# Row normalisation on ScalarE, and the first MLP products as three f32r passes instead of one f32 product

### Which function is being tuned?

```python
def _layer(x, wqkv, qs, ksc, wo, lg, lb, w1, b1, w2, b2):
    h = shift_token(x)                 # half of each row comes from the row before
    q, k, v = jnp.split(h @ wqkv, 3, axis=-1)      # 128 -> 3 x 512, 8 heads of 64
    q, k = l2norm(q) * qs, l2norm(k) * ksc
    q, k = rotary_xpos(q, k)
    o = local_attention(q, k, v)       # windows of 64, each sees itself and the one before
    x = x + o @ wo
    h = shift_token(x)
    h = (h - mu) / jnp.sqrt(var + 1e-05) * lg + lb
    h = h @ w1 + b1                    # 128 -> 2 x 341: the first MLP products
    a, g = jnp.split(h, 2, axis=-1)
    return x + (a * gelu(g)) @ w2 + b2
```

### What does the change do?

The rows that VectorE normalised behind the tiles of the fill and in the middle stage are normalised by ScalarE, as `scale * x + bias` with a table `shiftA` of `-mean * rstd`. Each first MLP product becomes three f32r passes: the weights of a layer are split once for a half into `w1_hi` (ScalarE) and `w1_lo` (GpSimd), without the DMA for each unit, and the rows `h2T` are split in each unit by a ScalarE copy and a VectorE subtraction that reads V's bank. The ScalarE copy stands ahead of the first exponentials instead of behind them, and VectorE's addition into `Y` at this tile stands directly behind its split. To set the weights of the second layer the loop of each half is cut in two. The mask is stored for one pair of heads and read four times over.

```diff
-            with eng.Fori(2, UNITS - 1) as i:
+            with eng.Fori(2, SEQS + 2) as i:
+                body(i, True, True, True)
+            after.get(SEQS + 1, nothing)()
+            with eng.Fori(SEQS + 2, UNITS - 1) as i:
                 body(i, True, True, True)
...
# middle stage, ScalarE (attention) and VectorE
                     nc.scalar.copy(qpT, ps[:, 4, :]).then_inc(eqT, 1)
+                    act.wait_ge(shiftA_set, 2)
+                    scaled_rows(act, j, ay)
...
+        def shifts(lo):
+            nc.vector.scalar_tensor_tensor(shiftA[:, lo:], meanA[:, lo:], -1.0, rstdA[:, lo:], ALU.mult, ALU.mult).then_inc(shiftA_set, 1)
+        def scaled_rows(act, j, done):
+            for n in range(TILES):
+                nc.scalar.activation(tile_of(Y, j, n), tile_of(X, j, n), ACT.Identity, bias=col_of(shiftA, j, n),
+                                     scale=col_of(rstdA, j, n)).then_inc(done, 1)
...
-                    rows(X, j, rstdA, lambda n: tile_of(Y, j, n), ay)
...
# SyncE
-                        sp.dma_start(w1[:, :], w1all[:, bass.ds(layer, 1), :]).then_inc(w1_in, 16)
...
# TensorE
-                    nc.tensor.matmul(bank[0:rows, :], w1[:, h * HID + off:h * HID + off + rows], h2T[:, :],
-                                     start=True, stop=True).then_inc(w1_ready, 1)
+                    cut = slice(h * HID + off, h * HID + off + rows)
+                    nc.tensor.matmul(bank[0:rows, :], w1_hi[:, cut], h2T_hi[:, :], start=True, stop=False)
+                    nc.tensor.matmul(bank[0:rows, :], w1_lo[:, cut], h2T_hi[:, :], start=False, stop=False)
+                    nc.tensor.matmul(bank[0:rows, :], w1_hi[:, cut], h2T_lo[:, :], start=False, stop=True).then_inc(w1_ready, 1)
...
-                                nc.tensor.matmul(bS[h][toks, :], eyeb[head, head], mask[head, 1 if s == 2 and w == 0 else 0, :],
+                                nc.tensor.matmul(bS[h][toks, :], eyeb[head, head], mask[head, 1 if s == 2 and w == 0 else 0, :].unsqueeze(1).to_broadcast([DH, PAIRS, P]),
...
                     if s == 1 and U2:
-                        pe.wait_ge(h2T_evac, unit - 1)
-                        pe.wait_ge(w1_in, 16 * (unit - 1))
+                        pe.wait_ge(w1_hi_set, w1_set[0])
+                        pe.wait_ge(w1_lo_set, w1_set[0])
+                        pe.wait_ge(h2T_done, unit - 1)
...
# ScalarE
+                    if s == 1 and U2:
+                        act.wait_ge(h2T_ready, unit - 1)
+                        nc.scalar.copy(h2T_hi[:, :], bV).then_inc(h2T_evac, 1)
                     if qs:
                         exponentials(0)
-                    if s == 1 and U2:
-                        act.wait_ge(h2T_ready, unit - 1)
-                        nc.scalar.copy(h2T[:, :], bV).then_inc(h2T_evac, 1)
...
+                    if f == 0 and isinstance(i, int) and i == 1:
+                        for j in range(3 + s, 4 + s if s < 3 else SEQS):
+                            first_rows(0, j)
+                    elif f == 1 and isinstance(i, int) and i < 2 and TILES * i + s + 1 < SEQS:
+                        first_rows(1, TILES * i + s + 1)
+            def first_rows(f, j):
+                act.wait_ge(shiftA_set, 1 if f == 0 else 3)
+                scaled_rows(act, j, a_ln)
+                act.wait_ge(a_ln, TILES * (SEQS * f + j + 1))
+                act.sem_inc(y_final, 1)
+            def mlp_weights(f, layer):
+                if f == 0 and layer == 0:
+                    act.wait_ge(tables_set, SETS)
+                wait(act, w1_ready, 6 * (UNITS * f + SEQS * layer))
+                nc.scalar.copy(w1_hi[:, :], w1all[:, layer, :]).then_inc(w1_hi_set, 1)
...
# VectorE
+                    def projected():
+                        dve.wait_ge(wo_ready, gP)
+                        nc.vector.tensor_tensor(yt(i - 1, s), bM[:, 0:D], yt(i - 1, s), ALU.add).then_inc(x1_done, 1)
...
                         if s == 1 or drain == 0:
                             pT_copy(1)
+                    if s == 1 and U2:
+                        dve.wait_ge(h2T_evac, unit - 1)
+                        nc.vector.tensor_tensor(h2T_lo[:, :], bV, h2T_hi[:, :].bitcast(F32), ALU.subtract).then_inc(h2T_done, 1)
+                    if s == 1 and U1 and U2:
+                        projected()
...
-                    if U1:
-                        dve.wait_ge(wo_ready, gP)
-                        nc.vector.tensor_tensor(yt(i - 1, s), bM[:, 0:D], yt(i - 1, s), ALU.add).then_inc(x1_done, 1)
+                    if U1 and not (s == 1 and U2):
+                        projected()
...
-                elif f == 0:
-                    for j in range(3 + s, 4 + s if s < 3 else SEQS):
-                        first_rows(f, j)
-                elif TILES * i + s + 1 < SEQS:
-                    first_rows(f, TILES * i + s + 1)
+                        shifts(lo)
...
-            def first_rows(f, j):
-                rows(X, j, rstdA, lambda n: tile_of(Y, j, n), a_ln)
-                dve.wait_ge(a_ln, TILES * (SEQS * f + j + 1))
-                dve.sem_inc(y_final, 1)
...
# GpSimd
+            def mlp_weights(f, layer):
+                pool.wait_ge(w1_hi_set, DEPTH * f + layer + 1)
+                nc.gpsimd.tensor_tensor(w1_lo[:, :], w1all[:, layer, :], w1_hi[:, :].bitcast(F32), ALU.subtract).then_inc(w1_lo_set, 1)
```

More of the change, by code:

```diff
@@ L47 @@
 FIRST, TABLES, HIDDEN, LATE = 2, 2, 2, 3
-ZEROS, SETS = 8, 3 + 7 * DEPTH
-EARLY_SETS = 3 + 6
+ZEROS, SETS = 8, 2 + 7 * DEPTH
+EARLY_SETS = 2 + 6
 AH, ADH, AF = 16, 8, 512
@@ L88, in constants @@
     seen = (a <= c) & (c <= a + WINDOW)
-    mask = np.zeros((P, 2, 2, P), f)
-    mask[:, :, :, :] = np.where(seen, 0.0, MASKED)[:, None, None, :]
-    mask[:, 1, :, :] += np.where(c < WINDOW, MASKED, 0.0)[:, None, :]
+    mask = np.zeros((P, 2, P), f)
+    mask[:, :, :] = np.where(seen, 0.0, MASKED)[:, None, :]
+    mask[:, 1, :] += np.where(c < WINDOW, MASKED, 0.0)
     hm = np.arange(P) // ADH
@@ L140, in build @@
         w1all = sb("w1all", [P, DEPTH, 2 * HID])
-        w1 = sb("w1", [P, 2 * HID])
+        w1_hi = sb("w1_hi", [P, 2 * HID], F32R)
+        w1_lo = sb("w1_lo", [P, 2 * HID], F32R)
         w2 = sb("w2", [P, DEPTH, 3, D])
         ropeL = sb("ropeL", [P, DEPTH, TILES, 2, 2, DH])
-        mask = sb("mask", [P, 2, 4 * P], BF16)
+        mask = sb("mask", [P, 2, P], BF16)
         cols = sb("cols", [P, COLUMNS])
@@ L182, in build @@
         hn = sb("hn", [P, TILES, D])
-        h2T = sb("h2T", [P, N])
+        h2T_hi = sb("h2T_hi", [P, N], F32R)
+        h2T_lo = sb("h2T_lo", [P, N], F32R)
         ff = sb("ff", [P, N])
@@ L202, in build @@
         rope = tables[:, 0:4 * TILES * DH].rearrange("p (a b c d) -> p a b c d", a=2, b=TILES, c=2)
-        mask32 = tables[:, 4 * TILES * DH:].rearrange("p (a n) -> p a n", a=2)
+        mask32 = tables[:, 4 * TILES * DH:4 * TILES * DH + 2 * P].rearrange("p (a n) -> p a n", a=2)
         wqkv_in = Y[:, SEQS * TILES:, :].rearrange("p t d -> p (t d)")[:, 0:3 * INNER * DEPTH].rearrange("p (l n) -> p l n", l=DEPTH)
@@ L213, in build @@
         rstdA = sb("rstdA", [P, SEQS * TILES])
+        shiftA = sb("shiftA", [P, SEQS * TILES])
         rstdB = sb("rstdB", [P, SEQS * TILES])
@@ L218, in build @@
         nA = sq[:, N:2 * N].rearrange("p (t d) -> p t d", t=TILES)
-        n1T = h2T
+        n1T = oT[:, :, :].rearrange("p c n -> p (c n)")
         qkA = t1[:, :, :, :].rearrange("p a h d -> p (a h d)").rearrange("p (t c) -> p t c", t=TILES)
@@ L249, in build @@
         hn_ready, h2T_ready, h2T_evac = sem("hn_ready"), sem("h2T_ready"), sem("h2T_evac")
-        w1_in, w1_ready, g_done, yT_done = sem("w1_in"), sem("w1_ready"), sem("g_done"), sem("yT_done")
+        w1_hi_set, w1_lo_set, h2T_done = sem("w1_hi_set"), sem("w1_lo_set"), sem("h2T_done")
+        w1_ready, g_done, yT_done = sem("w1_ready"), sem("g_done"), sem("yT_done")
         b2_added, w2_ready, ff_evac = sem("b2_added"), sem("w2_ready"), sem("ff_evac")
-        a_ln = sem("a_ln")
+        a_ln, shiftA_set = sem("a_ln"), sem("shiftA_set")
         ax1, astat, achain, an1, ay, aqk, abd, aden_done, aatt, aadd, an2, aout, ares, afin = (
@@ L430, in mlp @@
                         wait(pe, egelu, AFC * (k - 1) + c + 1)
-                        nc.tensor.matmul(ps[:, 1 + c, :], wa1[:, c * P:(c + 1) * P], n1T[:, :], start=True, stop=True).then_inc(pw1, 1)
+                        nc.tensor.matmul(ps[:, 1 + c, :], wa1[:, c * P:(c + 1) * P], n1T, start=True, stop=True).then_inc(pw1, 1)
                 if nxt:
@@ L454, in rows_out @@
                 act.wait_ge(ready, count)
-                nc.scalar.activation(n1T[:, :], ps[:, 0, :], ACT.Identity, bias=ab[:, :], scale=ag[:, :]).then_inc(done, 1)
+                nc.scalar.activation(n1T, ps[:, 0, :], ACT.Identity, bias=ab[:, :], scale=ag[:, :]).then_inc(done, 1)
             def attention(j, cur, nxt, prev):
@@ L570, in middle_dve @@
             attention_in(0)
+            shifts(0)
```

(33 more changed lines are left out.)

### What did one profiled run look like?

One profiled execution on the slowest core, in us unless ns is written; L12 is line 12 of the kernel. 1 busy time (PEld: TensorE's weight loads), 2 busy tenths in 40 slices (PEclk: granted clock), 3 DMA queues, 4 the chain that ended last, 5 costly groups with the idle time before them and its releaser, 6 DMA issues.

```text
span 1603.5 us, 43441 instructions
## 1 busy us (share of the span) xinstructions
PE 1421.4 (89%) x15128; PEld 1100.3 (69%) x15128; DVE 1151.1 (72%) x2384; ACT 1130.5 (70%) x3498; POOL 955.6 (60%) x838
## 2 busy tenths in 40 slices
PE   3679999999999999976879578999999999999996
PEld 2567777777777777754847356777777777777773
DVE  6897777777777777755744698777777777777762
ACT  2558888888888888841234266888888888888872
POOL 3556777777777777740000256777777777777762
PEclk8789999999999999988989789999999999999998
DMA  5110111111111111110000111111111111111111
GB/s 207 24 43 21 45 45 45 44 44 43 45 45 45 45 45 45 40 38 1 0 1 0 29 25 47 46 45 45 45 45 45 45 45 45 45 45 43 37 33 68
DMA packets 94277, 67.46 MB, mean 42 GB/s; under 512 B 73232, under 2 KB 73360, under 8 KB 94096
## 3 DMA queue, kind: packets, MB, share of 16 engines
q1 hardware_dynamic: 93018, 66.47, 16.1%
q10 hardware_dynamic: 1206, 0.29, 0.1%
HBM read 7.34 MB, written 2.10 MB: 6 GB/s over the span
## 4 chain that ended last, share of the span: by engine, by line
PE 35%; DVE 8%; ACT 8%; issue 4%; POOL 1%; DMA 0%; SPq 0%; DVEq 0%; POOLq 0%; ACTq 0%
PE ps L698 6%; PE ps L686 6%; ACT pr L929 5%; PE ps L712 3%; PE ps L723 3%; PE ps L778 3%; PE ps L705 3%; PE ps L835 2%; PE ps L431 2%; PE ps L440 2%; PE ps L808 2%; DVE nmax L1104 2%; DVE Y L347 1%; DVE ss L1098 1%; PE ps L383 1%
## 5 line engine op out<-in xcount | busy, mean ns | idle before, releaser
L1278 POOL TENSOR_TENSOR rot<-t,rot 128x512 f32<-128x512 f32 x256 | 327.6, 1280 | 186.8 <-DVE rot L1065 186.8
L1287 POOL TENSOR_TENSOR rot<-rot,rn 128x1024 f32<-128x1024 f32 x128 | 244.6, 1911 | 289.1 <-DVE rn L1084 282.4
L929 ACT ACTIVATE pr<-ps,nmax 128x128 f32<-128x128 f32 x1024 | 361.7, 378 | 75.4 <-DVE nmax L1104 75.4
L1305 POOL TENSOR_TENSOR pr<-pr,rs 128x512 f32<-128x512 f32 x256 | 261.9, 1044 | 87.0 <-DVE rs L1149 87.0
L1062 DVE TENSOR_TENSOR t<-ps,ropeL 128x512 f32<-128x512 f32 x256 | 175.4, 685 | 78.6 <-ACT sq L936 72.3
L698 PE MATMUL ps<-wqkv_hi,hT_hi 128*128 (+1 forms) x384 | 201.4, 524 | 26.5 <-DVE rot L1065 15.1
L929 ACT ACTIVATION_READ_ACCUMULATOR pr<-ps,nmax 128x1 f32 x1024 | 222.5, 217 | 0.0
L686 PE MATMUL ps<-h2T,w 128*128 128x512 f32 (+1 forms) x384 | 203.7, 632 | 7.2 <-ACT h2T L972 6.6
L1104 DVE TENSOR_REDUCE nmax<-ps 128x8 f32<-128x1024 f32 x128 | 156.3, 1221 | 40.3 <-PE ps L778 36.6
L835 PE MATMUL ps<-pT,Vm 128*64 128x64 f32 x2048 | 138.4, 233 | 47.0 <-DVE pT L1089 43.1
L1065 DVE TENSOR_TENSOR rot<-ps,ropeL 128x512 f32<-128x512 f32 x256 | 174.3, 681 | 0.0
(11 more groups left out here) (150 smaller groups left out, 2865.2 us busy)
## 6 DMA issues: line engine op xcount, KB each, us to landing
Vm<-Vs SPq DMA_DIRECT2D x224, 128.0 KB, 2.4
w<-w1all SPq DMA_DIRECT2D x32, 341.0 KB, 2.6
yst<-Y SPq DMA_DIRECT2D x32, 128.0 KB
h<-Y SPq DMA_DIRECT2D x30, 128.0 KB
yst<-Y SPq DMA_DIRECT2D x32, 112.0 KB
h<-Y SPq DMA_DIRECT2D x32, 112.0 KB
out<-X SPq DMA_DIRECT2D x8, 256.0 KB, 2.1
Y<-in_wqkv SPq DMA_DIRECT2D x2, 768.0 KB, 7.9
```

The source lines that it names most:

```text
L929: e = nc.scalar.activation(pr[:, ts % 2, b, :], bS[h][:, pair * P:(pair + 1) * P], ACT.Exp, bias=nmax[:, 4 * h + pair:4 * h + pair + 1], a ...
L1278: nc.gpsimd.tensor_tensor(rot[:, s, n, :], t1[:, n, :, :].rearrange("p h d -> p (h d)"), rot[:, s, n, :], ALU.add).then_inc(added[n], 1)
L1287: nc.gpsimd.tensor_tensor(both, both, rn[:, tn // 2, (tn % 2) * 2 * HEADS:(tn % 2 + 1) * 2 * HEADS] .unsqueeze(2).to_broadcast([P, 2 * HEA ...
L1305: nc.gpsimd.tensor_tensor(p4, p4, rs[:, 4 * b:4 * b + 4].unsqueeze(2).to_broadcast([P, 4, P]), ALU.mult).then_inc(pn_done, 1)
```

### What were the times without the change?

| | |
|---|---|
| time, median of 3 runs | 1605.23 us (1603.79 to 1606.14) |
| the profiled execution: its time, its span | 1605.38 us, 1603.5 us |
| TensorE matmuls (PE) busy | 1421.4 us, 89% |
| VectorE (DVE) busy | 1151.1 us, 72% |
| ScalarE (ACT) busy | 1130.5 us, 70% |
| GpSimd (POOL) busy | 955.6 us, 60% |
| from 200 to 600 us: PE, DVE, ACT, POOL busy | 97%, 75%, 83%, 73% |
| mean granted clock of TensorE | 0.959 of 2.4 GHz |

### What was expected?

TensorE was taken to set the pace in the steady part, with VectorE's rows on the chain in the fills. 1605 - 4 (steady part) - 13 (fills) + 3 (loops and drains) = 1591 us, range 1571 to 1606.

### What happened to the run time?

The edit saved 1.6% of the run time.

The changed kernel takes 1577.95 us (median of 4 runs, 1576.33 to 1584.81) against 1605.53 us of the kernel before: 27.6 us less, a ratio of 0.9838 with a 95% interval of 0.9812 to 0.9863. The time was forecast at 1591 us, in a range of 1571 to 1606 us.

A forecast was written before the change was run, and what follows sets the result against it.

The forecast's parts named there:

- The fills: Row normalisation moved from VectorE (3.2 us a set) to ScalarE (about 2.4 us): -7 us first fill, -6 us second.
- The wait for rot: In each steady unit VectorE's new split stands ahead of rn, so rot's transposes come about 0.6 us later.
- the two products ahead: First MLP products ahead of rot's transposes in each unit: they gain nothing, against 0.2 us counted for each product.
- The four products behind that wait: First MLP products behind rot's transposes in each unit: as three f32r passes they give back 0.8 us.
- the net of the steady part: Product gain less rot delay in the steady units: about -0.15 us a unit, -4 us in all.
- The loops and drains: One more loop in each half and the split in the drains: +3 us.
- The strongest way to the other side: Rot stall whole (0.7 us a unit), half the product gain lost: +12 us; ScalarE's rows long as VectorE's: about 1612 us.

### Why the forecast held, and which step of it was mis-sized

The main cause of the 27.6 us: 15 us come from the row normalisation that left VectorE in the two fills, and the larger part of the rest from the three f32r passes, which shorten each of 24 traced steady units by 0.6 us, less what the new split of the rows `h2T` takes (VectorE's subtraction for their low part). With the rows of the fills alone back on VectorE the kernel took 1592.9 us, 15.0 more than the changed kernel's 1577.95; with one f32 product in place of the passes alone it took 1596.2 us, 18.2 more. The two together are 33.2 us and more than the gain, because the split (2.8 us: with it left out the kernel took 1575.1 us) and the other parts of the change in the fills (2.3 us there) cost some of it back.

The measured time lies in the stated range, but the gain is nearly twice the 14 us that were forecast. The places were named rightly, two of the sizes were not, and one sum came out by luck.

**The fills: right in place, the sum in part by luck.** The forecast read from the chain of the kernel before that VectorE's rows hold it for 3.2 us a set (four tiles of 128 rows), that ScalarE would take 1.75 us and with the squares behind it a set would still cost 2.4 us, and took 13 us off for both fills: 6 us in the second, with seven sets, and 7 us in the first, with six. But six sets at its own 0.8 us are 5 us, so its terms give 10.4 us and not 13. The traces show 13.2 us (5.2 in the first fill and 8.0 in the second). ScalarE's sets measured 1.53 to 1.66 us on the chain, six of seven in the second fill followed by the squares, as forecast. The rows alone were worth 15.5 us of the fills, 1.2 us a set instead of 0.8; the remaining parts of the change gave back 2.3 us there, for which the forecast had no term. So the sum came out because 2.6 us too much in the adding, 5.1 us too little for the rows and the 2.3 us left out nearly cancel.

**The wait for rot: right in its place, wrong in its price.** The forecast said that the transposes of rot (q and k after their rotary turn) had no slack, that the split would delay rn (the factors of their norms) and with it rot by about 0.6 us, and that the two products ahead would gain nothing. In the changed kernel TensorE waits 0.95 us there in the traced unit, and the way to that point, from the product of k at the second tile, grew by 0.58 us (12.57 to 13.15 us); with one f32 product in place of the three passes the wait is 0.62 us instead and the way the same. But the forecast took the 0.6 us as lost. With the split left out a unit takes 39.9 us against 40.1: 0.18 us, not 0.6. Of the rest, TensorE then waits 0.18 us more for ScalarE's gelu and loses 0.13 us more at the scores. The step that failed is this one: a delay at one wait was charged in full, though a wait on another engine stands close behind it and takes part of it up.

**The four products behind that wait: somewhat less.** 0.8 us a unit was forecast; replacing the passes by one f32 product made a unit 0.62 us longer, about 0.16 us a product and not 0.2. The 0.96 us that were taken for an f32 product hold at one place of the unit; at another of the same trace it is 0.86 us. So the net of the steady part was forecast as -0.15 us a unit and -4 us in all (its own 0.8 less 0.6 would be -0.2 and, over 32 units, -6), and came out as about -0.45 us a unit (40.54 to 40.09) and -10.8 us in the 24 units between the fills and the drains: 0.62 gained, 0.18 lost.

**The loops and drains: too dear, in a small term.** 3 us were added for one more loop in each half and for the split in the drains. The unit at which the loop is cut takes 40.34 us in the first half and 40.33 in the second against 40.1 of its neighbours, 0.25 us each; the last unit with the last drain and the stores is 1.1 us shorter than before, and the last unit of the first half with its drain and the middle stage 1.5 us longer.

**The sum.** 1591 us was forecast, 14 us off 1605; 1577.95 us was measured, 27.6 us off. The steady part explains 7 us of the difference of 13.6 us and the loops and drains some 2.6; of the rest, about 4 us, the traces do not show the place, since the traced execution is the slowest, 6.9 us above the median.

**The strongest way to the other side** was the rot wait in full with half of the products' gain lost, and ScalarE's rows as long on the chain as VectorE's had been. Half of the product gain was lost (0.62 us a unit is left of 1.2), but the delay at rot cost 0.18 us and not 0.7, and ScalarE's rows have 11 us of the chain at the second fill where VectorE's had 22. The 12 us named for the first do not follow from its terms, as 0.7 us less half of 1.2 us is 3 us over 32 units; with them and the 3 us for loops and drains the case comes to 1611 us, as named. The wait for rot can be removed by order alone: with the roots and the three operations for rn moved ahead, all work kept, the kernel took 1561.5 us, 16.5 less than the changed kernel, and TensorE then waits 0.4 us a unit for gelu instead.

### What carries over to other kernels?

Work on an engine that has slack on average can still head the chain in a fill: read the chain of that stretch by line, and move the work to an engine that has slack there. Where a change speeds up the engine at the limit, look for the first place at which it meets another chain without slack, and before a delay there is charged in full, look for the next wait behind it, which may take part of it up: here 0.55 us at one wait cost the unit 0.18 us. Then look whether the operations that feed that chain can be put ahead of work that nobody waits for: here that was worth 16 us, as much as either part of the change.

### What did the runs show of the hardware?

VectorE's rows have two prices. The groups of the kernel before, in the middle stage (740 to 840 us) and in the second fill (890 to 985 us), same shape:

```profile
L347 DVE TENSOR_SCALAR Y<-X,meanA,rstdA x24 | 6.7, 342 | 0.0
...
L347 DVE TENSOR_SCALAR Y<-X,meanA,rstdA 128x128 f32<-128x128 f32 x32 | 27.3, 915 | 0.0
```

In the middle GpSimd stands still (0.0 us busy of 100) and one takes 342 ns; in the fill GpSimd works (44.5 us of 95) and one takes 915 ns in the mean. An operation of 32 numbers on each partition shows the same, in VectorE's and GpSimd's timelines of the kernel before, in a steady unit and at a place in the second fill:

```profile
412.54 1.21 DVE L1075 TENSOR_SCALAR ss<-ss 128x32 f32<-128x32 f32 x1
...
412.44 1.27 POOL L1278 TENSOR_TENSOR rot<-t,rot 128x512 f32<-128x512 f32 x1
...
911.94 0.18 DVE L1075 TENSOR_SCALAR ss<-ss 128x32 f32<-128x32 f32 x1
```

It takes 0.18 us at 911.94, where GpSimd is idle from 908.68 to 913.95; at 412.54 it takes 1.21 us and ends with GpSimd's addition (413.71). VectorE's operations that read PSUM keep their 0.68 to 0.69 us in the fill as in the steady part. The Trainium skill, page "SBUF — State Buffer", section "SBUF: two separate sides", says that VectorE and GpSimd share one pair of SBUF ports under an exclusive lock that is held for a whole instruction, which a VectorE operation needs in a two-port mode or with two SBUF inputs, while ScalarE has ports of its own. This case's traces agree, though no run changes GpSimd's work alone: VectorE's short operation ends with GpSimd's, those that read PSUM keep their time, and ScalarE's rows take 502 ns in the median of the second fill (477 to 558), with GpSimd at work beside them. The forecast used the long price from the rows, and so its 3.2 us a set held; but it did not see that by these rows the larger part of that price was a wait.
